# Rope attention and a recurrent layer of a decoder run as one unrolled stage

### Which function is being tuned?

```python
# x is [16, 128, 128]: 16 batches of 128 positions, 128 features
x = _layernorm(x + _L0_attn_ref(...))        # causal attention, 16 heads of 64
x = _layernorm(x + _L0_xattn_ref(...))       # alignment of two sequences
x = _layernorm(x + _L0_ffn_ref(...))         # 8 experts
x = _layernorm(x + _L1_attn_ref(...))        # attention, 32 heads of 32
x = _layernorm(x + _L1_xattn_ref(...))       # rope attention, below
x = _layernorm(x + _L1_ffn_ref(...))         # recurrent layer, below

def _L1_xattn_ref(query, key, value, Wq, bq, Wk, bk, Wv, bv, Wo, bo):   # 16 heads of 8
    q = (query @ Wq.T + bq).reshape(B, Sq, NHEAD, HEAD_DIM)
    k = (key @ Wk.T + bk).reshape(B, Sk, NHEAD, HEAD_DIM)
    v = (value @ Wv.T + bv).reshape(B, Sk, NHEAD, HEAD_DIM)
    q = q * cos + _rotate_half(q) * sin
    k = k * cos + _rotate_half(k) * sin
    scores = jnp.einsum('bqhd,bkhd->bhqk', q * scale, k)
    attn = jax.nn.softmax(scores, axis=-1)
    out = jnp.einsum('bhqk,bkhd->bqhd', attn, v).reshape(B, Sq, D_MODEL)
    return out @ Wo.T + bo

def _L1_ffn_ref(x, wf, uf, bf, wi, ui, bi, wc, uc, bc, wo, uo, bo, in_c):
    def step(c, xt):                          # 16 steps, one for each batch of x
        ft = jax.nn.sigmoid(xt @ wf.T + c @ uf.T + bf)
        it = jax.nn.sigmoid(xt @ wi.T + c @ ui.T + bi)
        gt = jnp.tanh(xt @ wc.T + c @ uc.T + bc)
        c = ft * c + it * gt
        return (c, None)
    c_final, _ = lax.scan(step, c0, x)
    return jnp.tanh(jnp.einsum('tbi,oi->tbo', x, wo) + c_final @ uo.T + bo)
```

### Which lines change?

Stages E and F become one, `rope_stage`, written out for all batches with no loop. The recurrent step of batch i runs among the slots of the attention of later batches, in two parts: the two sigmoid gates (`ra`) and the tanh gate (`rb`); a sigmoid is now (1 + tanh(a/2))/2, so all gates are tanh, with the state kept doubled and the weights halved once in the alignment stage. x is turned and q made for four batches at a time. v is packed so that the four slots add up in one 128x128 result, and the output product is one part. The probabilities of slot 3 are copied by VectorE, the others by ScalarE as before. The last output, the normalisation (in two halves) and the store (in four parts) are part of the stage.

```diff
+    def items_of(b):
+        quad = (b + 2) // 4 if (b + 2) % 4 == 0 and 0 <= b + 2 < NB else None
+        early, late = [[] for _ in range(4)], [[] for _ in range(4)]
+        if quad is not None:
+            early[0].append(("xt", quad))
+        if 0 <= b - 1 < NB:
+            late[1].append(("y", b - 1))
+        if quad is not None:
+            late[1].append(("qa", quad))
+        if 0 <= b - 2 < NB:
+            early[2].append(("rt", b - 2))
+            late[2].append(("ra", b - 2))
+        if quad is not None:
+            early[3].append(("qb", quad))
+        if 0 <= b - 2 < NB:
+            late[3].append(("rb", b - 2))
+        return early, late
...
+                    elif k in ("qa", "qb"):
+                        pe.wait_ge(moved["xt"], i + 1)
+                        w = weights["wq"] if k == "qa" else weights["wq_turned"]
+                        mm = pe.matmul(m[:, :], w, xT[:, :], start=True, stop=True)
+                    elif k == "y":
+                        pe.wait_ge(o_moved, i + 1)
+                        mm = pe.matmul(m[:, 0:P], oT[:, :], weights["wo"], start=True, stop=True)
+                    elif k == "rt":
+                        pe.wait_ge(done, i + 1)
+                        mm = pe.transpose(m[:, 0:P], x_all[:, i * D:(i + 1) * D], consts["ident"])
+                    else:
+                        pe.wait_ge(moved["rt"], i + 1)
+                        pe.wait_ge(c_ready, i + 1)
+                        for u, n in enumerate((0, 1) if k == "ra" else (2,)):
+                            at = slice(u * P, (u + 1) * P)
+                            pe.matmul(m[:, at], recurrent["w"][n], rT[:, i * P:(i + 1) * P],
+                                      start=True, stop=False)
+                            mm = pe.matmul(m[:, at], recurrent["u"][n], c_state[i % 2][:, :],
+                                           start=False, stop=True)
+                    mm.then_inc(made[k], 1)
...
+                            for n in range(4):
+                                mm = pe.matmul(po[32 * n:32 * n + 32, 0:P],
+                                               v[bv % 2][:, gv * P + n * 32:gv * P + n * 32 + 32],
+                                               probT[gv % 2][:, n * P:(n + 1) * P], start=gv == 0,
+                                               stop=gv == G - 1, skip_group_check=True)
...
+                pe.wait_ge(c_ready, NB + 1)
+                for c in range(4):
+                    for m in range(4):
+                        mm = pe.matmul(psc[c][:, m * D:(m + 1) * D], c_state[0][:, :], recurrent["uo"],
+                                       start=False, stop=True, skip_group_check=True)
+                    mm.then_inc(sums_made, 1)
...
+                        if g == 0 and 0 <= b - 3 < NB:
+                            act.wait_ge(made["rb"], b - 2)
+                            act.activation(gates[:, 2, :], bank_of("rb", b - 3)[:, 0:P], ACT.Tanh,
+                                           bias=recurrent["bias"][2]).then_inc(moved["rb"], 1)
...
+                        if g == 3 and 0 <= b - 2 < NB:
+                            i = b - 2
+                            act.wait_ge(made["ra"], i + 1)
+                            for n in range(2):
+                                ins = act.activation(gates[:, n, :], bank_of("ra", i)[:, n * P:(n + 1) * P],
+                                                     ACT.Tanh, bias=recurrent["bias"][n], scale=0.5)
+                            ins.then_inc(moved["ra"], 1)
+                        if 0 <= b < NB and g != 3:
+                            act.wait_ge(prob_turned, t + 1)
+                            wait(act, pv_made, t - 1)
+                            wait(act, probT_ready, t)
+                            act.activation(probT[g % 2][:, :], ppt[:, :], ACT.Copy).then_inc(probT_ready, 1)
...
+                        if quad is not None and g in (2, 3):
+                            k, n = (("qa", 0), ("qb", 1))[g - 2]
+                            dve.wait_ge(made[k], quad + 1)
+                            bias, turn = (("bq", "cos_q"), ("bq_turned", "sin_q"))[n]
+                            dve.scalar_tensor_tensor(
+                                qr[:, n, :].rearrange("p (b j) -> p b j", b=4),
+                                bank_of(k, quad)[:, :].rearrange("p (b j) -> p b j", b=4), weights[bias],
+                                consts[turn].rearrange("p (o j) -> p o j", o=1).broadcast_to([P, 4, P]),
+                                ALU.add, ALU.mult).then_inc(moved[k], 1)
+                        if g == 3 and 0 <= b < NB:
+                            dve.wait_ge(prob_turned, t + 1)
+                            dve.wait_ge(pv_made, t - 1)
+                            dve.wait_ge(probT_ready, t)
+                            dve.tensor_copy(probT[g % 2][:, :], ppt[:, :]).then_inc(probT_ready, 1)
...
+                        if g == 1 and 0 <= b - 3 < NB:
+                            i = b - 3
+                            dve.wait_ge(moved["ra"], i + 1)
+                            dve.wait_ge(moved["rb"], i + 1)
+                            dve.wait_ge(c_ready, i + 1)
+                            dve.scalar_tensor_tensor(parts[:, 0, :], gates[:, 0, :], 1.0, c_state[i % 2][:, :],
+                                                     ALU.add, ALU.mult).then_inc(parted, 1)
+                            dve.scalar_tensor_tensor(parts[:, 1, :], gates[:, 1, :], 1.0, gates[:, 2, :],
+                                                     ALU.add, ALU.mult).then_inc(parted, 1)
+                            dve.wait_ge(parted, 2 * i + 2)
+                            dve.scalar_tensor_tensor(c_state[1 - i % 2][:, :], parts[:, 0, :], 0.5,
+                                                     parts[:, 1, :], ALU.mult, ALU.add).then_inc(c_ready, 1)
```

More of the change, by code:

```diff
@@ L89, in attention_stage @@
 def attention_stage(nc, kind, x_all, xin_all, consts, weights, meanwhile=None):
-    rope = kind == "rope"
-    heads = {"causal": 16, "plain": 32, "rope": 16}[kind]
-    dh = {"causal": 64, "plain": 32, "rope": 8}[kind]
+    heads = {"causal": 16, "plain": 32}[kind]
+    dh = {"causal": 64, "plain": 32}[kind]
     G = heads // 4
-    rows = 128 // (4 if rope else 1)
-    dv = 32 if rope else dh
+    dv = dh
     inner = heads * dv
@@ L111, in attention_stage @@
     last_post = 2 if kind == "plain" else 1
-    if rope:
-        ITEMS = [("q0", 1, 1), ("y", 2, -1), ("xt", 3, 2)]
-    elif G == 4:
+    if G == 4:
         ITEMS = [("q0", 0, 1), ("k0", 0, 1), ("v0", 1, 1), ("q1", 1, 1), ("y", 2, -1),
@@ L124, in attention_stage @@
     names = [k for k, _, _ in ITEMS]
-    ON_VECTOR = {"causal": ("y", "xt"), "plain": ("y",), "rope": ("y", "q0")}[kind]
+    ON_VECTOR = {"causal": ("y", "xt"), "plain": ("y",)}[kind]
     def heads_of(g):
-        if rope:
-            return [(32 * g, 0, 4 * g + n) for n in range(4)]
         per = 128 // dh
@@ L148, in attention_stage @@
         xT = pair("xT", [P, P])
[L149 to L157, removed]
+        qT = pair("qT", [P, inner])
+        kT = pair("kT", [P, inner])
+        x_lead = [sb(f"x_lead{i}", [P, P], FP32R) for i in range(2)]
+        x_left = [sb(f"x_left{i}", [P, P], FP32R) for i in range(2)]
         v = pair("v", [P, heads, dv])
@@ L244, in scores @@
                         wait(pe, moved["q0"], b + 1)
-                        wait(pe, kv_ready if rope else moved["k0"], b + 1)
-                    elif g == G // 2 and not rope:
+                        wait(pe, moved["k0"], b + 1)
+                    elif g == G // 2:
                         wait(pe, moved["q1"], b + 1)
@@ L251, in scores @@
                     pair = psc[g % 4], psc[(g + 1) % 4]
[L252 to L257, removed]
                     causal = kind == "causal"
@@ L326, in body @@
                             gv, pv = (g - 1) % G, (p + (g == 0)) % 2
[L327 to L330, removed]
+                            if gv == 0:
                                 wait(pe, moved["v0"], bv + 1)
-                            elif gv == G // 2 and not rope:
+                            elif gv == G // 2:
                                 wait(pe, moved["v1"], bv + 1)
@@ L354, in _ @@
                 bodies(pe, body)
[L355 to L361, removed]
+                pe.wait_ge(prob_ready, NB * G)
+                for _ in range(8):
+                    pe.matmul(psc[0][:, :], consts["ident"], consts["f32"][:, 0:SPAN], start=True, stop=True)
             def move_item(eng, k, b, p, bank):
@@ L376, in move_item @@
                 if k == "xt":
-                    if not rope:
-                        wait(eng, parts_ready, 2 * b - 2)
+                    wait(eng, parts_ready, 2 * b - 2)
                     if kind == "causal":
@@ L525, in body @@
                             .then_inc(xin_ready, 1)
-                    if not rope and exists(b + 1):
+                    if exists(b + 1):
                         q = (p + 1) % 2
```

(205 more changed lines are left out.)

224 lines of the change are left out of this document (129 added, 95 removed).

### What did one profiled run look like?

The page is one execution under the profiler, slowest core; times in us unless marked ns, Lnnn a source line. Parts: engine busy times, 40 slices in busy tenths (PEclk is TensorE's granted clock), DMA queues, the critical chain, the costliest instruction groups (busy, mean ns, idle before and its releaser), DMA issues. The chain is left out here.

```text
span 1264.0 us, 26731 instructions
## 1 busy us (share of the span) xinstructions
PE 996.6 (79%) x8080; PEld 743.3 (59%) x8080; DVE 751.9 (59%) x1885; ACT 706.2 (56%) x2726; POOL 360.2 (28%) x803
## 2 busy tenths in 40 slices
PE   3999999986300248999969999999999689888673
PEld 2777777764200236777747777777777345444363
DVE  3555454454867875343344777777777366777635
ACT  3766666664300131111127999999999276677533
POOL 2222232330000065000000345444454524454400
PEclk9999999998755578999978999999999766778987
DMA  6500000001442020000000000000000000000000
GB/s 203 129 2 0 1 0 0 0 2 34 72 62 67 0 68 1 1 1 0 0 0 2 2 2 0 0 0 0 0 0 2 1 1 1 0 0 0 1 1 33
DMA packets 23400, 21.64 MB, mean 17 GB/s; under 512 B 5008, under 2 KB 21424, under 8 KB 22544
## 3 DMA queue, kind: packets, MB, share of 16 engines
q1 hardware_dynamic: 17296, 17.01, 5.3%
q10 hardware_dynamic: 6048, 3.95, 1.7%
HBM read 16.74 MB, written 4.22 MB: 17 GB/s over the span
## 5 line engine op out<-in xcount | busy, mean ns | idle before, releaser
L409 ACT ACTIVATE plain_prob<-plain_psc,plain_negmax 128x128 f32<-128x128 f32 x512 | 183.5, 397 | 0.0
L409 ACT ACTIVATION_READ_ACCUMULATOR plain_prob<-plain_psc,plain_negmax 128x1 f32 x512 | 122.2, 239 | 0.0
L1267 ACT ACTIVATE moe_act<-moe_a 128x512 f32<-128x512 f32 x48 | 28.7, 597 | 147.0 <-PE moe_g L1208 147.0
L447 DVE TENSOR_REDUCE plain_negmax<-plain_psc 128x4 f32<-128x512 f32 x128 | 87.8, 687 | 13.3 <-PE plain_psc L265 13.1
L409 ACT ACTIVATE rope_prob<-rope_psc,rope_negmax 128x128 f32<-128x128 f32 x256 | 91.3, 390 | 5.5 <-DVE rope_negmax L447 5.5
L439 DVE TENSOR_TENSOR plain_prob<-plain_prob,plain_share 128x512 f32<-128x512 f32 x128 | 91.0, 711 | 4.4
L409 ACT ACTIVATE causal_prob<-causal_psc,causal_negmax 128x128 f32<-128x128 f32 x256 | 91.1, 386 | 1.6 <-DVE causal_negmax L447 1.6
L421 ACT ACTIVATE plain_probT<-plain_ppt 128x512 f32<-128x512 f32 x128 | 78.6, 614 | 18.7 <-PE plain_ppt L349 18.5
L349 PE MATMUL plain_ppt<-const_f_sb,plain_prob 128*128 128x128 f32 x512 | 84.3, 288 | 0.2
L421 ACT ACTIVATE causal_probT<-causal_ppt 128x512 f32<-128x512 f32 x64 | 38.9, 607 | 64.5 <-PE causal_ppt L349 64.5
L292 PE MATMUL plain_pmm<-plain_xT,w_L_attn_w_qkv 128*128 128x128 f32 x512 | 73.4, 289 | 1.5 <-ACT plain_xT L371 1.5
(11 more groups left out here) (354 smaller groups left out, 2509.9 us busy)
## 6 DMA issues: line engine op xcount, KB each, us to landing
w_L_ffn_c_fc<-in_L_ffn_c_fc_dram SPq DMA_DIRECT2D x1, 1536.0 KB, 10.7
w_L_attn_w_qkv<-in_L_attn_w_qkv_dram SPq DMA_DIRECT2D x1, 1536.0 KB, 6.3
x_all<-in_x_dram SPq DMA_DIRECT2D x4, 256.0 KB, 7.6
w_L_attn_w_qkv<-in_L_attn_w_qkv_dram SPq DMA_DIRECT2D x1, 1024.0 KB, 11.0
ctx_all<-in_ctx_dram SPq DMA_DIRECT2D x1, 1024.0 KB, 5.1
ctxT_all<-in_ctx_T_dram SPq DMA_DIRECT2D x1, 1024.0 KB, 7.0
dist_dram<-dtw_a SPq DMA_DIRECT2D x8, 128.0 KB, 2.5
out_dram<-x_all SPq DMA_DIRECT2D x1, 1024.0 KB, 3.9
```

Source lines behind the costliest of these rows:

```text
L409: ins = act.activation(prob[ge % 2][:, n * P:(n + 1) * P], psc[ge % 4][:, n * P:(n + 1) * P], ACT.Exp, bias=negmax[:, ge % 4, n:n + 1], ac ...
L447: dve.tensor_reduce(negmax[:, gm % 4, :], psc[gm % 4][:, :].rearrange("p (h k) -> p h k", h=4), AX.X, ALU.max, negate=True).then_inc(max_r ...
L1267: act.activation(act_a[u][:, :], up[u][0][:, :], ACT.Silu)\
```

### How long did it take before?

| | us |
|---|---|
| median of 3 runs | 1265.03 (1250.94 to 1266.21) |
| the profiled execution: its own time | 1265.8 |
| its span | 1264.0 |
| ScalarE's table load at the start of the rope stage | from 1003.13 |
| first rope scores of the first and of the last batch | 1007.7 and 1180.63 |
| last rope result in x | from 1200.16, 0.40 |
| turning x for the recurrent stage | from 1201.80 |
| one recurrent step | 2.11 |
| last recurrent state | 1241.90, 0.29 |
| statistics of the last normalisation begin | 1249.98 |
| store begins | 1259.74 |

### What happened to the run time?

New time over old: 0.968, so faster.

| | before | after |
|---|---|---|
| median, us | 1260.2 (1250.94 to 1266.21, 4 runs) | 1219.38 (1213.35 to 1224.45, 4 runs) |
| ratio of after to before | | 0.968, 95% interval 0.9592 to 0.9769 |
| profiled execution: its own time and span | 1265.8 and 1264.0 | 1224.45 and 1222.3 |

What follows compares the result with a forecast made beforehand. Two limits were taken to alternate in the rope attention: VectorE with the chain through late q, and TensorE at 1.2 GHz. Rope end near 1194.5 us plus a 21 us tail gave 1215.5, predicted as 1216, range 1200 to 1236.

Steps and rivals of the forecast that it cites:

- The prediction's tail: From the last rope result to the end: 21 us instead of 63, with the recurrent steps beneath the attention.
- its four terms: Behind the last rope result: one step 3.7 us, first tanh about 2, sums and normalisation 10.5, last store 4.3.
- The step's term: Behind the last rope result: only one recurrent step is left, 3.7 us.
- The prediction's loop: The 16 rope attention batches: 10.9 us a batch on average against 11.5, 9 us less over 15 periods.
- the wait for q: Rope attention batch: TensorE's 1.66 us wait for VectorE's late q goes.
- the account of a batch: Rope batch: VectorE loses 0.9 and 0.4 us, gains 0.7 and 1.0; TensorE loses 0.9, gains 1.5; ScalarE 0.6 heavier.
- The wider first q: Rope part: making the wider first q costs 3 us.
- The base: Whole kernel: the forecast started from 1265 us as the time before the change.

### Why was the prediction right?

The main cause of the measured 41 us is that the 16 recurrent steps, which ran in series behind the attention, run beneath it. In the trace of the kernel before, 63.4 us lie between the last rope result and the end; after, 28.2, which is 35.3 less, 30.6 of it ahead of the last recurrent state. With the steps alone put back behind the attention the kernel took 1.0075 of the time of before (interval 0.9968 to 1.0181) instead of 0.968: the gain was gone. With the steps there and TensorE given as many idle products (products that nobody reads) in their old places, which keep its clock up, the ratio was 0.9937, still 32 us above the changed kernel. Both undone kernels charge about 15 us more for the series than before did, as a step takes 3.11 us in them and 2.11 in before; by this estimate about 17 of the 32 us are what hiding is worth against the steps of before, net of what the hidden steps cost.

The hidden steps aren't free in the loop. Four batches at full clock take 41.34 us with them and 38.04 without, 0.8 us a batch, an estimated 12 us over the loop. The rest of the change pays for that: four batches of before take 41.58. The whole loop from the first to the last scores doesn't show the cost, 158.2 us with the steps and 158.9 with them left out, because the clock was 0.89 with them and 0.81 without.

The prediction's tail came out too short. It said that after the last rope result one step of 3.7 us is left, and 21 us in all (its four terms, 3.7, 2, 10.5 and 4.3, add up to 20.5); it is 28.2. The step's term was mis-sized: from the last rope result to the last state it took 1205.19 - 1194.15 = 11.0 us. The others were sized well: 1206.88 - 1205.19 = 1.7 us to the first tanh of the output, and 15.4 from there to the end against 14.8. TensorE takes its items in the order of the program, and between the two parts of the step before last the products of the output (2.07 and 2.08 us at half clock) stand ahead of the tanh gate's, while ScalarE waits 4.24 us for that gate in the timeline of after. So two steps, not one, lie behind the last result.

The prediction's loop went the right way, with too small a gain and for the wrong reason. It said 10.0 us a batch at full clock, because the wait for q goes, and 10.9 on the mean, 9 us less over 15 periods; measured were 10.3 at full clock, 10.4 before, and 158.2 / 15 = 10.5 on the mean, 14.7 us less in the profiled pair. The step that failed is the account of a batch: without the steps it would be 9.5 us, so the wait's removal and the rest do shorten it, by 0.9, but the steps, which the prediction set off against savings on each engine, put 0.8 back.
The two misses, 7.2 us too little in the tail and 5.7 too little gain in the loop, nearly cancel, which is luck. The wider first q was sized well (3 us, measured 2.8). The base was lucky too: the forecast of 1216 us took 49 us off 1265, and the kernel before has a median of 1260.2 over four executions, so that a gain of 41 us, 8 less than promised, still ends 3.4 us from the forecast.

What stays open: how much the wide q, the packed v, the copy on VectorE and the missing hardware loop are worth each. Together they are worth 0.9 us a batch at full clock, which the steps use up; they weren't parted. Open too is why the clock of the changed kernel held without a break, while with idle products in place of the steps it fell twice in the loop.

### What carries over to other kernels?

A chain of small dependent steps behind a pipelined stage is best put into the slots of that stage, one part to a slot, if each engine there has a wait to give; price it by the stretch between the last result of the stage and the end, and look in each engine's program order for work that comes between the last steps. Where TensorE is neither full nor idle, look at the granted clock before and after: work added to it can pay for itself and work taken from it can cost time, so an undo experiment needs a partner with products in the place of those taken away. What hidden work costs is read from stretches at the same clock, with it and without it (41.34 and 38.04 us here), and not from whole loops. When an item is made for four batches at once, count the batch that makes it too.

### What did the runs show of the hardware that wasn't expected?

Idle products made two kernels faster: ratio 1.0075 to 0.9937 with the recurrent steps behind the attention, and 0.9714 to 0.9585 with the steps left out. In the kernel before they gave 0.994, at the edge of the noise. In all three the clock of the whole run is higher in every execution with them than in any without: 0.902 or more against 0.899 or less, 0.898 against 0.894, 0.911 against 0.902. The fall comes in the middle of steady work: with the steps left out TensorE was 76% busy at a mean clock of 0.98 from 1040 to 1100 us and was then granted 0.56 of full speed for 28 us, though its program stayed the same.
